# Four graph layers on one core: layer 3's second projection split into high and low halves and taken head by head, normalisations finished on ScalarE, PSUM banks shared anew, all engine orders rewritten

## The chip, the cores and the metric

The kernel runs on one core of a Trainium2 chip. Its metric is the device time of one launch in microseconds (us). The cores' engines are TensorE (PE, with its weight loads as PEld), VectorE (DVE), ScalarE (ACT), GpSimd (POOL) and SyncE (SP), which here only issues DMAs. Each engine runs its own instructions in program order and waits on semaphores for the others.

## The reference

32 graphs of 256 nodes with 256 features, in fp32, pass through four layers over one adjacency matrix; behind each, x becomes layernorm(x + layer(x)).

- Layer 0: attention with 8 heads of 32 features; the scores are masked by adj, then softmax, values and an output projection.
- Layer 1: `deg * (x Wi + b) + adj (x Wj)`.
- Layer 2: one graph attention head. A score is leaky(e_src[i] + e_dst[j]), masked, softmax, times `x W`.
- Layer 3: four graph attention heads of 256 features, each followed by elu; the four results side by side (1024 features, "h") are multiplied by `W_out` (1024 x 256), one more graph attention head works on that product, then elu, a feed-forward pair with relu, an addition, a layernorm with gamma and beta, and the outer residual with the last layernorm.

## The kernel before, in words

A graph is 256 nodes, held as two chunks of 128 partitions, so nearly every tile is 128 x 2 x 256 floats, one PSUM bank. The work of a graph is cut into steps named by stream and step: stream a is layer 0, b layers 1 and 2, c layer 3 up to the product with `W_out`, d the rest. `TABLE` gives each step a place on every engine that takes part (the columns are PE, DVE, ACT, POOL, SP). A place is `100 * delay + rank`: in iteration i of a loop over 32 graphs plus 5 more iterations, the engine runs the step for graph i - delay, and the ranks (0 to 58) order the steps within the iteration. Up to six graphs are so under way at once, and each engine's instruction stream is this fixed order. The loop body is one `Fori` for iterations 5 to 31 (to 30 on SP); the five iterations ahead and the five behind are written out with the steps of missing graphs left out. "Fill" is used below for the first five iterations, "drain" for the last five.

Number formats set what a matmul costs. An fp32 product (`product`, L458, and the join, L652) shows two records for a matmul. A split product (`split_product` L467, `wide_product` L545) uses fp32r operands: each factor is a high half (the value as fp32r) and a low half (the rest), and three matmuls high x high, high x low, low x high are summed in PSUM, each one record. The high half is written by ScalarE out of PSUM (`copy`, L740), the low half by VectorE out of the same bank less the high half (for instance L1128, L1142).

The join (`c_join` on PE, L652) waits for all four heads, then multiplies the 128 x 1024 activations `c_hT` by `w5` (1024 x 258: `W_out` and two folded columns for the next attention), 8 matmuls into bk_d for the first 128 nodes and 8 into bk_cm for the others. VectorE copies bk_d to `c_h2`, ScalarE bk_cm.

The eight banks are bk_at (layer 0's transposes, and k), bk_as (q, v, layer 0's scores), bk_ao (its mix and output projection), bk_b, bk_cs (layer 3's scores, and the transpose of x3), bk_ct (its transposes, f and f1), bk_cm (wh, mixes, half of the join) and bk_d (stream d, half of the join).

A normalisation: VectorE runs bn_stats and bn_aggr (L982, L986), POOL adds eps and takes the power -1/2 (`power`, L1230, L1232), VectorE applies `(x - mean) * rstd` in two tensor_scalars (L995): norm0, norm1, norm2 and norm4. Norm3 applies itself with gamma (L1180, L1187).

A head of layer 0: PE scores (2 matmuls), VectorE masks and takes the minimum (L1018), ScalarE exponentials (L768), VectorE reciprocal, POOL divides (L1270), PE transposes four blocks (L451), ScalarE copies. For q and k, 24 small DMAs a graph, issued by SP (L416), lay the three halves one above the other (`a_qs`, `a_ks`) before scores 0 of the graph may start.

PE's order before, by rank (step and head; a to d are the streams): b mix, a s1, c m1, a s2, b out, c t3, a t0, c m2, a s3, b x, a t1, a out, c m3, a s4, a t2, b z0, a s5, a t3, **join**, a s6, a mix0, c x, b z1, a s7, a t4, c f, d scores, c wh0, c f1, c s0, a q, a t5, c wh1, d turn, c s1, b near, a t6, d mix, a t7, c s2, c wh2, a k, a mix1, a v, c t0, d x, c wh3, d ffn1, b scores, c t1, c s3, c m0, d ffn2, b turn, c t2, a s0. (s scores, t turn, m mix.) A "turn" is four 128 x 128 transposes.

## Time and profile before

| | |
|---|---|
| median of three runs | 1811.95 us (1811.08 to 1812.72) |
| the profiled execution | 1813.51 us, its span 1811.7 us |
| PE busy | 1694.1 us (94%), 11024 matmul records |
| PEld busy | 1481.7 us (82%) |
| VectorE busy | 1462.4 us (81%) |
| ScalarE busy | 1175.9 us (65%) |
| POOL busy | 975.7 us (54%) |
| chain that ended last | PE 88%, VectorE 6%, ScalarE 2%, issue 2% |
| TensorE clock granted, mean | 0.963 of full speed |

A busy share of an engine counts its recorded instructions; a matmul's record runs on for some 0.16 us after the next one has started, so the pace of PE is read from the starts and not from the durations. The chain is the work followed back from the last instruction.

### The profile page before, as it was taken

What the parts mean: (1) busy time and instruction counts of PE and PEld (TensorE: products, weight loads), DVE (VectorE), ACT (ScalarE), POOL (GpSimd) and SP (SyncE); (2) the same over time, 40 slices, a digit from 0 to 9 for tenths busy, and PEclk for the clock granted to TensorE, in tenths of its full rate; (3) what the DMA queues carried; (4) which work ended last, traced back from release to release, by engine and by line L of the source; (5) the groups of instructions that cost most, each with busy time, mean ns of one, the idle gap of its engine ahead of it and who ended that gap; (6) DMA issues with size and microseconds to landing.
All of it is one profiled execution on the core that took longest, in us unless ns stands there. A gap on an engine that the chain in (4) does not pass through costs nothing.

```text
span 1811.7 us, 39040 instructions
## 1 busy us (share of the span) xinstructions
PE 1694.1 (94%) x11024; PEld 1481.7 (82%) x11024; DVE 1462.4 (81%) x5056; ACT 1175.9 (65%) x3244; POOL 975.7 (54%) x1647
## 2 busy tenths in 40 slices
PE   5567999999999999999999999999999999999875
PEld 4445889888888888888888888888888888887763
DVE  4455788888888888888888888888888888888763
ACT  4434678766676678666676677666677677664441
POOL 2243466556655566566655566566655566554331
PEclk6678999999999999999999999999999999999987
DMA  7211111222111112222111112222111112100000
GB/s 212 52 47 45 36 49 48 52 52 52 43 39 39 41 47 51 52 52 52 42 39 41 41 46 52 52 52 52 41 39 41 41 46 52 47 13 7 7 7 12
DMA packets 69736, 82.97 MB, mean 46 GB/s; under 512 B 14784, under 2 KB 44864, under 8 KB 69568
## 3 DMA queue, kind: packets, MB, share of 16 engines
q1 hardware_dynamic: 69120, 81.72, 17.6%
q10 hardware_dynamic: 576, 0.79, 0.2%
q8 instruction: 17, 0.28, 0.1%
q14 instruction: 23, 0.19, 0.0%
HBM read 23.73 MB, written 8.39 MB: 18 GB/s over the span
## 4 chain that ended last, share of the span: by engine, by line
PE 88%; DVE 6%; ACT 2%; issue 2%; SPq 1%; POOL 1%; DMA 1%; DVEq 0%; POOLq 0%; ACTq 0%
PE bk_cm L467 10%; PE bk_cm L545 9%; PE bk_d L458 9%; PE bk_b L458 6%; PE bk_at L451 6%; PE bk_d L652 6%; PE bk_cm L652 6%; PE bk_as L467 5%; PE bk_b L545 5%; PE bk_as L508 4%; PE bk_ct L451 3%; PE bk_ao L526 3%; PE bk_ao L458 3%; PE bk_at L467 3%; PE bk_d L451 2%
## 5 line engine op out<-in xcount | busy, mean ns | idle before, releaser
L1270 POOL TENSOR_SCALAR a_p<-a_p,a_inv 128x256 f32<-128x256 f32 x512 | 283.3, 566 | 178.3 <-DVE a_inv L1032 178.2
L1018 DVE CUSTOM_DVE_ANT_0 a_s<-bk_as,neg 128x256 f32<-128x256 f32 x512 | 196.3, 421 | 135.4 <-PE bk_as L508 112.2
L768 ACT ACTIVATE a_p<-a_s,a_max 128x256 f32<-128x256 f32 x512 | 254.5, 500 | 32.2 <-DVE a_max L1018 23.8
L1270 POOL TENSOR_SCALAR c_p<-c_p,c_inv 128x256 f32<-128x256 f32 x256 | 132.2, 528 | 247.4 <-DVE c_inv L1138 247.4
L451 PE MATMUL bk_at<-ident,a_p 128*128 128x128 f32 x1024 | 159.5, 279 | 14.7 <-ACT a_pT L740 9.6
L740 ACT ACTIVATE a_pT<-bk_at 128x512 f32<-128x512 f32 x256 | 151.7, 592 | 31.3 <-PE bk_at L451 29.0
L1280 POOL TENSOR_SCALAR c_nf<-neg,c_f 128x256 f32<-128x256 f32 x256 | 137.8, 553 | 58.4 <-DVE c_f L1123 58.4
L740 ACT ACTIVATE x3T_h<-bk_cs 128x512 fp32r<-128x512 f32 x32 | 19.1, 598 | 223.0 <-PE bk_cs L451 223.0
L782 ACT ACTIVATE c_p<-c_s,c_nm 128x256 f32<-128x256 f32 x320 | 158.6, 500 | 6.0 <-DVE c_s L1086 6.0
L467 PE MATMUL bk_cm<-c_pT_h,wh_h 128*128 128x256 f32 x512 | 152.4, 298 | 7.2 <-DVE c_hT L1147 7.2
L508 PE MATMUL bk_as<-a_ks,a_qs 96*128 96x256 f32 x512 | 125.0, 327 | 36.3 <-DMA a_ks<-a_kl 13.5
L467 PE MATMUL bk_cm<-c_pT_l,wh_h 128*128 128x256 f32 x512 | 145.2, 284 | 0.0
L467 PE MATMUL bk_cm<-c_pT_h,wh_l 128*128 128x256 f32 x512 | 145.0, 283 | 0.0
L451 PEld LDWEIGHTS bk_at<-ident,a_p 128*128 128x128 f32 x1024 | 122.8, 143 | 22.0 <-ACT a_pT L740 15.2
L508 PEld LDWEIGHTS bk_as<-a_ks,a_qs 96*128 96x128 f32 x512 | 91.6, 201 | 50.9 <-issue 26.6
L652 PE MATMUL bk_d<-w,c_hT 128*128 128x258 f32 x512 | 122.2, 393 | 5.5 <-DVE c_hT L1147 5.5
L1230 POOL TENSOR_TENSOR norm_ve<-norm_mv,eps 128x2 f32<-128x2 f32 x160 | 35.3, 221 | 169.1 <-DVE norm_mv L986 169.1
L740 ACT ACTIVATE c_pT_h<-bk_ct 128x512 fp32r<-128x512 f32 x128 | 76.0, 594 | 76.7 <-PE bk_ct L451 73.9
L1232 POOL TENSOR_TENSOR norm_rstd<-norm_ve,minus_half 128x2 f32<-128x2 f32 x160 | 112.6, 704 | 12.5
L1086 DVE SCALAR_TENSOR_TENSOR c_s<-c_s 128x512 f32<-128x512 f32 x160 | 117.1, 732 | 0.0
L652 PE MATMUL bk_cm<-w,c_hT 128*128 128x258 f32 x512 | 116.8, 380 | 0.0
L1081 DVE CUSTOM_DVE_ANT_0 c_s<-bk_cs,c_nf 128x256 f32<-128x256 f32 x256 | 96.8, 415 | 24.6 <-POOL c_nf L1280 23.8
(203 smaller groups left out, 5516.8 us busy)
## 6 DMA issues: line engine op xcount, KB each, us to landing
a_qs<-a_qh SPq DMA_DIRECT2D x256, 64.0 KB, 2.0
a_ks<-a_kh SPq DMA_DIRECT2D x248, 64.0 KB, 2.0
a_xT<-in_xT_dram SPq DMA_DIRECT2D x32, 256.0 KB, 2.7
a_x<-in_x_dram SPq DMA_DIRECT2D x32, 256.0 KB, 2.9
a_qs<-a_ql SPq DMA_DIRECT2D x128, 64.0 KB, 2.0
out_dram<-c_out SPq DMA_DIRECT2D x32, 256.0 KB, 2.2
a_ks<-a_kl SPq DMA_DIRECT2D x124, 64.0 KB, 2.0
c_hT<-in_a_dram SPq DMA_DIRECT2D x1, 1024.0 KB, 7.1
```

The costliest lines, as they stand in the source:

```text
L451: last = pe.transpose(dst[:, c, r * P:(r + 1) * P], src[:, r, c * P:(c + 1) * P], ident[:])
L458: last = pe.matmul(dst[:, m, :], lhsT[:, k, m * P:(m + 1) * P], rhs[:, k, :], start=(k == 0), stop=(k == chunks - 1))
L467: last = pe.matmul(dst[:, m, :], a[:, k, m * P:(m + 1) * P], b[:, k, :], start=(n == 0), stop=(n == 2 * len(pairs) - 1))
L508: last = pe.matmul(bk_as[:, m, :], a_qs[:, h % HG, h // HG, m * P:(m + 1) * P], a_ks[:, h % HG, h // HG, :], start=True, stop=True)
L545: last = pe.matmul(flat, a[:, k, m * P:(m + 1) * P], b[:, k, :, :].rearrange("p a b -> p (a b)"), start=(n == 0), stop=(n == 2 * len(pairs ...
L652: last = pe.matmul(flat, c_hT[:, k, m * P:(m + 1) * P], w5[:, k, :], start=(k == 0), stop=(k == HC - 1))
L740: act.activation(dst, src, ACT.Copy).then_inc(done.sem, 1)
L768: last = act.activation(a_p[:, h % 2, m, :], a_s[:, h % 2, m, :], ACT.Exp, bias=a_max[:, h % 2, m:m + 1], scale=-1.0, accum_out=a_sum[:, h ...
L782: last = act.activation(p[:, m, :], s[:, m, :], ACT.Exp, bias=nm[:, m:m + 1], scale=-1.0, accum_out=total[:, m:m + 1])
L1018: last = dve.tensor_tensor_reduce(a_s[:, h % 2, m, :], bk_as[:, m, :], neg[:, m, :], -SCALE, HUGE, ALU.add, ALU.min, a_max[:, h % 2, m:m + 1])
L1270: last = pool.tensor_scalar(p[:, m, :], p[:, m, :], inv[:, m:m + 1], 1.0, ALU.mult, ALU.mult)
L1280: last = pool.tensor_scalar(nf[:, m, :], neg[:, m, :], f1(m), 1.0, ALU.add, ALU.mult)
```

## The change

- The join is split. `w5` becomes `w5_h` and `w5_l`. After each head's mix VectorE writes elu to `c_el`, ScalarE copies it to fp32r (`el`), VectorE subtracts (`el`), and PE adds that head's share at once: 12 fp32r matmuls with 258 columns, accumulating over the heads in two banks of their own. Step `h2` reads them out when head 3 has been added.
- Norm0, norm1, norm2 and norm4 are applied on ScalarE as `x * rstd + nb` (two activations each); POOL computes nb = -mean * rstd in two more small instructions in every `power`, norm3's too.
- Banks: bk_ao is gone, layer 0's mix and output projection use bk_at; k moves from bk_at to bk_as; bk_cs is gone, layer 3's scores and the transpose of x3 use bk_ct. The two banks freed hold the join's sums. The waits follow the banks.
- `a_x` is gone: x is loaded straight into `a_res` and the bias is added in place, so the load of the next graph waits for norm0's end and no longer for the addition. `c_p` is the same tile as `c_s`, `b_p` the same as `b_s`. `a_oT` is copied in two halves. Several set-up tiles lie elsewhere; the loads for stream c are 19 DMAs and wait for more of the set-up.
- All places in `TABLE` are new. The delays: out of layer 0 211 to 128 on PE, norm0 237 (DVE) to 205 (ACT), x of b 309 to 241, x of c 421 to 353, x of d 545 to 530, ffn2 552 to 542, q 30 to 6.

PE's order after, by rank: a mix0, c s0, a s7, **join2**, c wh0, c s1, a q, a t4, b near, **join3**, c wh1, d scores, a t5, a k, c t0, c wh2, a t6, a v, c s2, d turn, c wh3, a t7, c t1, d mix, b scores, a mix1, c s3, c m0, a out, b turn, d x, c t2, a s0, b mix, c m1, a s1, b out, a s2, d ffn1, a s3, a t0, b x, d ffn2, c t3, a s4, a t1, c m2, b z0, **join0**, a t2, **join1**, a s5, a t3, c x, c m3, a s6, c f, b z1, c f1.

```diff
-        ("join", 0, 518, 458, 519, 500, None),
+        ("norm", 0, None, None, 205, None, None),
+        ("el", 0, None, 431, 435, None, None),
+        ("el", 1, None, 444, 447, None, None),
+        ("el", 2, None, 456, 457, None, None),
+        ("el", 3, None, 503, 506, None, None),
+        ("join", 0, 448, None, None, None, None),
+        ("join", 1, 450, None, None, None, None),
+        ("join", 2, 503, None, None, None, None),
+        ("join", 3, 509, None, None, None, None),
+        ("h2", 0, None, 509, 512, 505, None),
+        ("norm4", 0, None, None, 556, None, 503),
...
-        bk_at, bk_as, bk_ao = bank("bk_at"), bank("bk_as"), bank("bk_ao")
+        bk_at, bk_as = bank("bk_at"), bank("bk_as")
         bk_b = bank("bk_b")
-        bk_cs, bk_ct, bk_cm = bank("bk_cs"), bank("bk_ct"), bank("bk_cm")
+        bk_ct, bk_cm = bank("bk_ct"), bank("bk_cm")
+        bk_h2 = [bank("bk_h2_0"), bank("bk_h2_1")]
         bk_d = bank("bk_d")
...
             def load_next(g, h):
...
-                sp.wait_ge(a_res_set.sem, a_res_set.at(g))
-                sp.dma_start(a_x[:], graph_rows(x, g + 1)).then_inc(x_loaded.sem, 16)
+                sp.wait_ge(n0.done.sem, n0.done.at(g))
+                sp.dma_start(a_res[:], graph_rows(x, g + 1)).then_inc(x_loaded.sem, 16)
...
             def ak(g, _):
-                pe.wait_ge(xT_low_set.sem, xT_low_set.at(g))
-                pe.wait_ge(pT_set.sem, pT_set.at(g, -1))
-                split_product(bk_at, (wk_h, wk_l), (a_xT_h, a_xT_l)).then_inc(k_in.sem, 1)
+                pe.wait_ge(ql_set.sem, ql_set.at(g))
+                split_product(bk_as, (wk_h, wk_l), (a_xT_h, a_xT_l)).then_inc(k_in.sem, 1)
             def av(g, _):
-                pe.wait_ge(ql_set.sem, ql_set.at(g))
+                pe.wait_ge(kl_set.sem, kl_set.at(g))
                 split_product(bk_as, (a_xT_h, a_xT_l), (wv_h, wv_l)).then_inc(v_in.sem, 1)
...
             def a_turn(g, h):
-                if h > 0:
+                if h == 0:
+                    pe.wait_ge(n0.in_ready.sem, n0.in_ready.at(g, -1))
+                elif h % HG == 0:
+                    pe.wait_ge(oT_set.sem, oT_set.at(g, h // HG - 1))
+                else:
                     pe.wait_ge(pT_set.sem, pT_set.at(g, h - 1))
                 pe.wait_ge(pn_set.sem, pn_set.at(g, h))
                 turn(bk_at, a_p[:, h % 2]).then_inc(pT_in.sem, 1)
             def a_mix(g, c):
-                if c == 0:
-                    pe.wait_ge(n0.in_ready.sem, n0.in_ready.at(g, -1))
                 pe.wait_ge(pT_set.sem, pT_set.at(g, c * HG + HG - 1))
...
             def cx(g, _):
                 pe.wait_ge(n2.done.sem, n2.done.at(g))
-                pe.wait_ge(cs_set.sem, cs_set.at(g, -1))
-                turn(bk_cs, x3).then_inc(cxT_in.sem, 1)
+                pe.wait_ge(cpT_set.sem, cpT_set.at(g, -1))
+                turn(bk_ct, x3).then_inc(cxT_in.sem, 1)
             def cf(g, _):
                 pe.wait_ge(x3T_low_set.sem, x3T_low_set.at(g))
-                pe.wait_ge(cpT_set.sem, cpT_set.at(g, -1))
...
             def c_scores(g, h):
                 if h == 0:
-                    pe.wait_ge(rows_set.sem, rows_set.at(g))
-                pe.wait_ge(cs_set.sem, cs_set.at(g, h - 1))
-                pe.matmul(bk_cs[:, 0, :], row_of[:, h, :], c_rows[:], start=True, stop=True).then_inc(cs_in.sem, 1)
+                    pe.wait_ge(cf_set.sem, cf_set.at(g))
+                elif h == 1:
+                    pe.wait_ge(cs_set.sem, cs_set.at(g, 0))
+                else:
+                    pe.wait_ge(cpT_set.sem, cpT_set.at(g, h - 2))
+                pe.matmul(bk_ct[:, 0, :], row_of[:, h, :], c_rows[:], start=True, stop=True).then_inc(cs_in.sem, 1)
             def c_turn(g, h):
-                if h > 0:
+                if h < H3 - 1:
+                    pe.wait_ge(cs_set.sem, cs_set.at(g, h + 1))
+                else:
                     pe.wait_ge(cpT_set.sem, cpT_set.at(g, h - 1))
                 pe.wait_ge(cpn_set.sem, cpn_set.at(g, h))
                 turn(bk_ct, c_p[:, h % 2]).then_inc(cpT_in.sem, 1)
...
-            def c_join(g, _):
-                pe.wait_ge(ch_set.sem, ch_set.at(g))
-                pe.wait_ge(n3.in_ready.sem, n3.in_ready.at(g, -1))
-                for m, dst in enumerate((bk_d, bk_cm)):
+            def c_join(g, h):
+
+                if h == 0:
+                    pe.wait_ge(h2a_set.sem, h2a_set.at(g, -1))
+                    pe.wait_ge(h2b_set.sem, h2b_set.at(g, -1))
+                pe.wait_ge(hT_set.sem, hT_set.at(g, h))
+                parts = [(k, a, b) for k in range(DC) for a, b in ((c_hT_h, w5_h), (c_hT_h, w5_l), (c_hT_l, w5_h))]
+                for m, dst in enumerate(bk_h2):
                     flat = dst[:, :, :].rearrange("p a b -> p (a b)")[:, 0:D + 2]
-                    for k in range(HC):
-                        last = pe.matmul(flat, c_hT[:, k, m * P:(m + 1) * P], w5[:, k, :],
-                                         start=(k == 0), stop=(k == HC - 1))
+                    for n, (k, a, b) in enumerate(parts):
+                        last = pe.matmul(flat, a[:, h % 2, k, m * P:(m + 1) * P], b[:, h * DC + k, :],
+                                         start=(h == 0 and n == 0), stop=(h == H3 - 1 and n == len(parts) - 1))
                 last.then_inc(h2_in.sem, 1)
             def d_scores(g, _):
                 pe.wait_ge(h2a_set.sem, h2a_set.at(g))
                 pe.wait_ge(h2b_set.sem, h2b_set.at(g))
+                pe.wait_ge(n3.in_ready.sem, n3.in_ready.at(g, -1))
...
+            def a_mix(g, c):
+                act.wait_ge(ao_in.sem, ao_in.at(g, -1))
+                copy(a_oT[:, c, :], bk_at[:, c, :], o_in, o_in.at(g, c), oT_set)
+
+            def a_mix_first(g, c):
...
-                act.activation(c_e[:, 0], bk_cm[:], ACT.Relu, scale=-1.0).then_inc(cr_set.sem, 1)
+                act.wait_ge(ch_set.sem, ch_set.at(g, h - 1))
+                act.activation(c_e[:], bk_cm[:], ACT.Relu, scale=-1.0).then_inc(cr_set.sem, 1)
                 act.wait_ge(cr_set.sem, cr_set.at(g, h))
-                act.activation(c_e[:, 1], c_e[:, 0], ACT.Exp, scale=-1.0).then_inc(ce_set.sem, 1)
+                act.activation(c_e[:], c_e[:], ACT.Exp, scale=-1.0).then_inc(ce_set.sem, 1)
+
+            def c_el_(g, h):
+
+                act.wait_ge(h2_in.sem, h2_in.at(g, h - 2))
+                copy(c_hT_h[:, h % 2], c_el[:], ch_set, ch_set.at(g, h), hT_high_set)
...
+
+            def norm_apply(n, g, src, dst, *free):
+
+                act.wait_ge(n.powers_ready.sem, n.powers_ready.at(g))
+                for sig, value in free:
+                    act.wait_ge(sig.sem, value)
+                for m in range(NC):
+                    last = act.activation(dst[:, m, :], src[:, m, :], ACT.Identity, bias=n.nb[:, m:m + 1], scale=n.rstd[:, m:m + 1])
+                last.then_inc(n.done.sem, 1)
...
             def c_mix_(g, h):
                 dve.wait_ge(ce_set.sem, ce_set.at(g, h))
-                dve.scalar_tensor_tensor(c_hT[:, h * DC:(h + 1) * DC, :], c_e[:, 1], -1.0, bk_cm[:], ALU.add, ALU.max)\
+                dve.wait_ge(hT_set.sem, hT_set.at(g, h - 1))
+                dve.scalar_tensor_tensor(c_el[:], c_e[:], -1.0, bk_cm[:], ALU.add, ALU.max)\
                     .then_inc(ch_set.sem, 1)
-            def c_join(g, _):
+            def c_el_(g, h):
+                dve.wait_ge(hT_high_set.sem, hT_high_set.at(g, h))
+                dve.tensor_tensor(c_hT_l[:, h % 2], c_el[:], c_hT_h[:, h % 2].bitcast(F32), ALU.subtract).then_inc(hT_set.sem, 1)
+
+            def c_h2_(g, _):
                 dve.wait_ge(h2_in.sem, h2_in.at(g))
-                dve.tensor_copy(c_h2[:, 0, :], bk_d[:, :, :].rearrange("p a b -> p (a b)")[:, 0:D + 2]).then_inc(h2a_set.sem, 1)
+                dve.tensor_copy(c_h2[:, 0, :], bk_h2[0][:, :, :].rearrange("p a b -> p (a b)")[:, 0:D + 2]).then_inc(h2a_set.sem, 1)
...
             def power(n):
                 def step(g, _):
-                    pool.wait_ge(n.mv_ready.sem, n.mv_ready.at(g))
-                    pool.tensor_tensor(n.ve[:], n.mv[:, :, 1], eps[:], ALU.add).then_inc(n.ve_ready.sem, 1)
-                    pool.wait_ge(n.ve_ready.sem, n.ve_ready.at(g))
-                    pool.tensor_tensor(n.rstd[:], n.ve[:], minus_half[:], ALU.pow).then_inc(n.rstd_ready.sem, 1)
+                    pool.wait_ge(n.sums_ready.sem, n.sums_ready.at(g))
+                    pool.tensor_tensor(n.ve[:], n.mv[:, :, 1], eps[:], ALU.add).then_inc(n.powers_ready.sem, 1)
+                    pool.wait_ge(n.powers_ready.sem, n.powers_ready.at(g, 0))
+                    pool.tensor_tensor(n.rstd[:], n.ve[:], minus_half[:], ALU.pow).then_inc(n.powers_ready.sem, 1)
+                    wait_apart(pool, (n.powers_ready, n.powers_ready.at(g, 1)))
+                    for m in range(NC):
+                        last = pool.tensor_scalar(n.nb[:, m:m + 1], n.mv[:, m, 0:1], n.rstd[:, m:m + 1], -1.0, ALU.mult, ALU.mult)
+                    last.then_inc(n.powers_ready.sem, 1)
                 return step
```

## Rows read from the trace of the kernel before

**Rows 1.** Busy time in stretches: us, busy us of each engine, clock, DMA share.
```profile
212.40:1589.60 1377.20, 1377.01 (x9290) 1222.33 (x9289) 1200.75 (x4176) 979.85 (x2727) 819.20 (x1375) 1.00 0.18 46
0.00:212.40 212.40, 138.30 (x787) 111.54 (x788) 111.37 (x434) 102.52 (x283) 75.25 (x133) 0.78 0.31 83
1589.60:1811.70 222.10, 178.83 (x951) 147.84 (x949) 150.28 (x448) 93.51 (x236) 81.24 (x140) 0.91 0.03 9
```
**Rows 2.** The chain that ended last, the join's pieces: start, us, what.
```profile
263.52 3.49 PE bk_d L652 x16
...
1538.67 3.49 PE bk_d L652 x16
...
1772.07 5.64 PE bk_d L652 x16
1777.70 3.50 PE bk_cm L652 x16
```
**Rows 3.** Timeline of PE round the join: start, us, engine, line, instruction.
```profile
926.45 3.65 PE L652 MATMUL bk_d<-w,c_hT 128*128 128x258 f32 x16
929.94 3.65 PE L652 MATMUL bk_cm<-w,c_hT 128*128 128x258 f32 x16
933.24 0.58 PE L508 MATMUL bk_as<-a_ks,a_qs 96*128 96x256 f32 x2
```
**Rows 4.** Timeline of PE, first instruction of each step in one stretch.
```profile
900.61 0.39 PE L467 MATMUL bk_as<-wv_h,a_xT_h 128*128 128x256 f32 x1
...
902.15 0.60 PE L451 MATMUL bk_ct<-ident,c_p 128*128 128x128 f32 x4
902.58 0.60 PE L451 MATMUL bk_d<-ident,c_o 128*128 128x128 f32 x4
902.94 0.48 PE L545 MATMUL bk_cm<-w_h,x3T_h 128*128 128x512 f32 x1
...
904.42 1.89 PE L458 MATMUL bk_d<-c_s,wf 128*128 128x256 f32 x8
...
907.15 0.28 PE L467 MATMUL bk_cm<-c_pT_h,wh_h 128*128 128x256 f32 x1
...
908.58 1.89 PE L458 MATMUL bk_d<-wf,c_pT 128*128 128x256 f32 x8
```
**Rows 5.** Groups by line on VectorE and POOL: count, busy us, mean ns, idle before.
```profile
L995 DVE TENSOR_SCALAR x<-b_t,norm_mv,norm_rstd 128x256 f32<-128x256 f32 x128 | 54.2, 463 | 1.8 <-POOL norm_rstd L1232 1.1 <-POOL c_res L1309 0.7
L995 DVE TENSOR_SCALAR c_out<-c_o,norm_mv,norm_rstd 128x256 f32<-128x256 f32 x64 | 35.7, 598 | 4.3 <-POOL norm_rstd L1232 4.3
L995 DVE TENSOR_SCALAR x<-a_res,norm_mv,norm_rstd 128x256 f32<-128x256 f32 x64 | 28.3, 486 | 0.0
L1086 DVE SCALAR_TENSOR_TENSOR c_s<-c_s 128x512 f32<-128x512 f32 x160 | 117.1, 732 | 0.0
L1230 POOL TENSOR_TENSOR norm_ve<-norm_mv,eps 128x2 f32<-128x2 f32 x160 | 35.3, 221 | 169.1 <-DVE norm_mv L986 169.1
L1265 POOL TENSOR_TENSOR a_res<-a_x,attn_bias 128x512 f32<-128x512 f32 x32 | 41.2, 1288 | 0.7 <-DVE x L995 0.7
```
**Rows 6.** Groups by line on ScalarE.
```profile
L768 ACT ACTIVATE a_p<-a_s,a_max 128x256 f32<-128x256 f32 x512 | 254.5, 500 | 32.2 <-DVE a_max L1018 23.8 <-PE bk_at L451 8.2
L740 ACT ACTIVATE a_xT_h<-a_xT 128x512 fp32r<-128x512 f32 x32 | 19.9, 621 | 0.0
```
**Rows 7.** Timeline of all engines: k leaves PE, ScalarE and VectorE follow.
```profile
1001.46 0.28 PE L467 MATMUL bk_at<-a_xT_h,wk_l 128*128 128x256 f32 x1
...
1001.82 0.82 ACT L750 ACTIVATE a_kh<-bk_at,bkc 128x256 fp32r<-128x256 f32 x2
...
1002.68 0.88 DVE L1004 SCALAR_TENSOR_TENSOR a_kl<-bk_at,bkc,a_kh 128x256 fp32r<-128x256 f32 x2
```
**Rows 8.** Timeline of SP's queue: the first and the last stacking DMAs of a graph.
```profile
995.99 2.42 SPq L416 DMA_DIRECT2D a_qs<-a_qh  x4
...
1008.59 2.49 SPq L416 DMA_DIRECT2D a_ks<-a_kl  x4
```

More of the change, by code:

```diff
@@ L167, in overtaken @@
         return places[early] + 100 <= places[late]
-    assert not overtaken(DVE, "mix", "norm4") and not overtaken(DVE, "scores", "norm3")
+    assert not overtaken(DVE, "scores", "norm3")
     assert not overtaken(DVE, "turn", "ffn2")
@@ L1011, in ak @@
             def ak(g, _):
-                low(a_kl, bk_at, bkc, a_kh, kh_set, g, kl_set)
+                low(a_kl, bk_as, bkc, a_kh, kh_set, g, kl_set)
             def a_scores(g, h):
```

348 lines of the change are left out of this document (179 added, 169 removed).

## The prediction

> **What bounds the kernel now.** I read first the busy time in stretches. Between the first join and the last one of the loop body PE is busy 1377.01 of 1377.20 us at full clock; VectorE has 1200.75, ScalarE 979.85, POOL 819.20 [rows 1]. So 76% of the time is one steady stretch in which PE never runs dry; ahead of it lie 212.4 us of fill with PE busy 65%, behind it 222.1 us of drain with PE busy 81%. Next the chain that ended last. The join's first half stands in it at 263.52 and, 25 graphs on, at 1538.67 us [rows 2]: 1275.15 / 25 = 51.01 us a graph. In that stretch the time is the sum of PE's steps, and the other engines matter only where they let PE run dry. Per graph they are busy 1200.75 / 27 = 44.5 us (VectorE), 36.3 (ScalarE) and 30.3 (POOL) of those 51.
>
> **The join.** Its two halves start at 926.45 and 929.94 and the next step at 933.24 [rows 3]: 3.49 + 3.30 = 6.79 us of PE a graph. After, it is 4 steps of 12 fp32r matmuls with 258 columns. The nearest steps are the 12-matmul products with 256 columns: 907.15 to 908.58 = 1.43 us behind an fp32r step, 900.61 to 902.15 = 1.54 us behind an fp32 one [rows 4]. By the new order joins 0, 2 and 3 follow fp32r steps and join 1 a turn, with 258/256 on top: 3 x 1.44 + 1.55 = 5.87 us. Saved: 0.92 us a graph. Bounds: all four at 1.44 save 1.03, all four at 1.55 save 0.59. That 258 columns cost as 256 do is not shown by a row; the other end is a matmul at the fp32 pace of 6.79 / 16 = 0.42 us, 48 x 0.42 = 20.4 us, and I take the near end since operands and record kind are those of the products.
>
> **The other PE steps** keep their counts and sizes. What changes is who stands behind whom: an fp32r step behind an fp32 one is 0.11 us dearer (1.54 against 1.43), and a turn is 0.43 ahead of another turn and 0.36 ahead of an fp32r step [rows 4]. Counting in both orders gives 15 entries into fp32r before and 15 after, and 11 against 12 fp32 pairs: +0.07 at most, taken as 0. Steady period: 51.01 - 0.92 = 50.09 us.
>
> **Work moved between the other engines, per graph.** VectorE loses the normalisations' last steps, (54.2 + 35.7 + 28.3) / 32 = 3.69 us, and gains four subtractions 128x512. Both inputs lie in SBUF, as in the 0.732 us row of L1086 [rows 5]: 2.93 us. It lands at 44.5 - 0.8 = 43.7 of 50.1 us. ScalarE gains 8 activations at 0.50, 4 copies at 0.62 and at most 0.38 for the copy in halves (2 x 0.50 - 0.62) [rows 6]: 6.9 us, so 43.2 of 50.1. POOL gains 10 small instructions near 0.22 us [rows 5]: 32.5 us. All stay under PE's sum; the cover is 6.4 us on VectorE, 6.9 on ScalarE. If it were gone, PE would wait at the hand-overs below.
>
> A POOL pass over a tile takes 1.29 us [rows 5]. On VectorE the same tensor_scalar with the same shape has means of 463, 486 and 598 ns [rows 5], so something holds VectorE up at times. The Trainium skill's page "SBUF — State Buffer" ("Who interferes with whom") says that a VectorE instruction with two SBUF inputs and a GpSimd one that reads SBUF lock each other out for the whole instruction. By that rule each new subtraction may sit out a POOL pass, 4 x 1.29 = 5.2 us a graph: VectorE at 48.9 of 50.1 us, still under PE. The trace agrees as far as these means go; the rule speaks against the change and feeds the slower rival.
>
> **Shared banks: the new waits.** With 6 working banks where 8 were, a step must wait until the step ahead in its bank is read out. Each hand-over has to fit under the PE steps between. (1) k to v, both now in bk_as. k's last matmul starts at 1001.46, the next could start at 1001.58; ScalarE writes 1001.82 to 1002.64, VectorE 1002.68 to 1003.56 [rows 7]: 2.0 us. Between lie two turns and wh2. From 902.94 to 904.42 a wh step is 1.48 us [rows 4], so 0.43 + 1.48 + 0.44 = 2.35; spare 0.3. (2) x of c to f, now in bk_ct: the same path, 0.6 (L740 kind) + 0.7 (VectorE) + 0.3 for hops = 1.6, under mix 3 and scores 6, 1.43 + 0.3; spare 0.1 to 0.2. (3) ffn1 to ffn2: two halves on ScalarE, 0.85 + 0.3, under scores 3, a turn and x of b, 0.3 + 0.43 + 0.44 = 1.17; spare 0. (4) Mix and output projection in bk_at: mix 1 to output has c s3 and c m0 between, 1.6 us, for a copy of at most 0.5. Queued behind a late hand-over on VectorE are the score passes of both streams, and PE waits for those. Each is free by its own numbers, with spares of 0 to 0.3; queueing could cost between 0 and about 1.5 us a graph. I take 0.05: VectorE idles 6.4 us a graph, the distance to the row in which PE lost 0.2 us in 27 graphs [rows 1] is small, and for 27 graphs that is 1.4 us.
>
> **DMAs.** The stacking of q and k keeps SP from 995.99 to 1011.08, 24 issues in 15.1 us [rows 8], and the last must land before scores 0. From q's start that is q 1.43, the copies 2.0 and 15.1 = 18.5 us and the landing; in the new order the 25 steps between q and scores 0 make 22 to 23 us by the paces above. The landing may take 3.5 us until scores 0 waits; I cost it at nothing. The x load moves behind norm0's end; SP is then held until ScalarE's rank 5, ahead of q's copies at rank 9, and behind it stand only the xT load and q's stacking, so it costs nothing. If ScalarE ran late there, the stacking and scores 0 would move with it, one for one.
>
> **Fill and drain.** The fill is bound by the chain through the stacking and a head's round trip, neither of which changes: 212.4 us taken over. In the drain the last graph's join costs 5.64 + 3.50 = 9.14 us on the chain [rows 2]; after, its last quarter stands there, behind a copy and a subtraction: 0.62 + 0.73 + 0.2 for hops + 1.5 to 3.0 (at 2.4 or at 1.2 GHz; the same 16 records take 5.64 us here and 3.49 in the steady stretch) = 3.1 to 4.6. Saved 4.5 to 6.0, I take 5.3. The four joins before it save 0 to 0.92 each, together 2. Against this a graph's way is longer in the new table: from q to ffn2 5 iterations and 22 of 56 ranks before, 5 and 36 of 59 after, 0.22 iteration more. At the drain's pace that is 0 (the steps left out thin the iterations) to 11 us; I take 7.
>
> **Sum,** against the profiled execution's own span: 1811.7 - 27 x 0.92 (24.8) + 1.4 - 5.3 - 2 + 7 = 1788.0 us. Outside the span lie 1813.51 - 1811.7 = 1.8 us, and that execution was 1.6 above the median of the runs shown, so 1788 us.
>
> **The rivals.**
> - *A, forecast (0.58):* PE stays the bound with a period of 49.9 to 50.3. 1777 to 1801 with the drain's bounds.
> - *B, slower than before (0.17): VectorE's queue becomes the bound by the shared banks.* Place: the score passes and low halves that now hand bk_as and bk_ct on. For it: spares near 0 in three places, two engines at 86 to 87% where one was. Against it: VectorE's load falls. It decides from 24.8 + 0.3 - 1.4, about 23.7 us over 27 graphs, that is 0.9 us of waits more a graph; with 1.5 more in all places, 1788 + 27 x 1.5 = 1828 us.
> - *C, waits eat the gain in part (0.12):* 0.4 to 0.9 us a graph, 1799 to 1812, at 0.6: 1804 us. Same rows as B.
> - *D, better (0.12):* the join's first steps fill holes in the drain, the longer way costs nothing and the fill shortens as scores 0 to 6 move into the first iteration: 1788 - 7 - 8 = 1773 us; 8 is a fill iteration, 212.4 / 5 = 42.5 us, by 0.2.
> - *E, the change doesn't do what it says (0.01):* 258 columns run at the fp32 pace, 20.4 - 6.8 = 13.6 us a graph more, 1811.7 + 32 x 13.6 = 2247 us.
>
> **How the numbers follow.** The predicted time is A's, 1788. A measurement tells 0.2%, 3.6 us. Faster by more than that: all of A and D and most of C (0.08): 0.78. Within: the rest of C and the edge of B, 0.06. Slower: 0.16. The range leaves out a little of D and B's upper part: 1770 to 1818; A's own is 1777 to 1801.
>
> **What would show it.** Period from join to join 50.1 us, with PE busy all of it. Four join steps of 1.43 to 1.55. VectorE 87%, ScalarE 86%, POOL 65% in the steady stretch. No row of waits of PE on VectorE there; rows "bk_as" or "bk_ct" waiting for VectorE would mean B or C, waits on the DMA of a_ks a stacking that ran out. The last join step to the end some 33 us. The prediction is wrong if the period is above 50.5 or the time outside the steady stretch moves by more than 12 us.

## The result, and the profile after

| | before | after |
|---|---|---|
| median of five runs | 1812.27 us (1811.08 to 1812.72) | 1801.4 us (1799.53 to 1804.15) |
| ratio, 95% interval | | 0.9942 (0.9927 to 0.9956) |
| span of the profiled execution | 1811.7 us | 1797.7 us |

The change brings 0.6%; 1788 us had been forecast, 1.3% less than before. To find the missing 13 us I go by one landmark: the turn of c_o, a step of TensorE that both kernels have once a graph in bank bk_d. Its first and its 27th start, from the timeline of PE, the kernel before and then the changed one:

```profile
239.46 0.60 PE L451 MATMUL bk_d<-ident,c_o 128*128 128x128 f32 x4
...
1565.70 0.60 PE L451 MATMUL bk_d<-ident,c_o 128*128 128x128 f32 x4
```
```profile
245.91 0.60 PE L470 MATMUL bk_d<-ident,c_o 128*128 128x128 f32 x4
...
1562.53 0.60 PE L470 MATMUL bk_d<-ident,c_o 128*128 128x128 f32 x4
```

This cuts the spans in three. Up to graph 0: 239.46 and 245.91, 6.5 us later. The 26 periods: 1326.2 and 1316.6, that is 51.01 and 50.64 us a graph, 9.6 us less where 0.92 x 26 = 24 us had been forecast. From there to the end: 246.0 and 235.2, 10.8 us less. 6.5 - 9.6 - 10.8 = -14.0, the difference of the spans. The loss against the forecast is in the steady stretch. There, the windows of the changed kernel (columns as in [rows 1]):

```profile
239.00:1302.40 1063.40, 1052.65 (x7561) 946.23 (x7561) 916.60 (x3174) 893.54 (x2394) 689.30 (x1281) 1.00 0.18 47
```
The same stretch of the kernel before:
```profile
239.00:1302.40 1063.40, 1063.25 (x7167) 944.13 (x7166) 929.28 (x3234) 757.36 (x2106) 633.19 (x1061) 1.00 0.18 46
```

TensorE was idle for 0.15 us in 21 graphs and now is for 10.75. The other engines are where they were expected: VectorE 86%, ScalarE 84%, POOL 65%. On the page of the changed kernel the chain that ended last is no longer TensorE's alone (88% before):

```profile
PE 63%; POOL 12%; DVE 11%; issue 8%; ACT 3%; SPq 1%; DMA 0%; POOLq 0%; DVEq 0%; ACTq 0%
```

The join itself did what was forecast. PE's timeline round two of its four steps; each step is 12 records some 0.12 us apart, of which the first is shown, and the last two rows are two turns behind the second join step:

```profile
1071.10 0.28 PE L680 MATMUL bk_h<-w_h,c_hT_h 128*128 128x258 f32 x1
...
1072.53 0.60 PE L470 MATMUL bk_at<-ident,a_p 128*128 128x128 f32 x4
1072.89 0.36 PE L680 MATMUL bk_h<-w_h,c_hT_h 128*128 128x258 f32 x1
...
1074.42 0.40 PE L526 MATMUL bk_as<-a_ks,a_qs 96*128 96x256 f32 x2
1074.65 0.60 PE L470 MATMUL bk_at<-ident,a_p 128*128 128x128 f32 x4
1075.63 0.65 PE L470 MATMUL bk_ct<-ident,x 128*128 128x128 f32 x4 [0.37 <-ACT x L933]
```

1.43 and 1.53 here, 1.44 for each of the other two: 5.84 us for 6.79 before [rows 3]. But the turn that starts at 1074.65 takes until 1075.63, 0.98 us instead of 0.44: the step behind it, x of c, waits for ScalarE's normalisation. The waits of PE and ScalarE over the stretch 240 to 1580 (us in total, times, longest):

```profile
PE bk_ct L470 <- ACT x L933: 9.8, 26, 0.4
```
```profile
ACT x L933 <- POOL c_res L1364: 15.0, 26, 0.6
```

And ScalarE waits for POOL. x is written over its last value, so the residual c_res of the graph before must have been made from it. POOL's timeline of that time, with the row of ScalarE that follows:

```profile
1069.44 0.64 POOL L1283 TENSOR_TENSOR norm_ve<-norm_mv,eps 128x2 f32<-128x2 f32 x1
1070.15 0.91 POOL L1285 TENSOR_TENSOR norm_rstd<-norm_ve,minus_half 128x2 f32<-128x2 f32 x1
1071.27 0.85 POOL L1288 TENSOR_SCALAR norm_nb<-norm_mv,norm_rstd 128x1 f32<-128x1 f32 x2 [0.21 <-POOL norm_rstd L1285]
1072.10 0.94 POOL L1326 TENSOR_SCALAR a_p<-a_p,a_inv 128x256 f32<-128x256 f32 x2
1073.00 1.29 POOL L1364 TENSOR_TENSOR c_res<-x,betar 128x512 f32<-128x512 f32 x1
...
1074.40 1.09 ACT L933 ACTIVATE x<-b_t,norm_nb,norm_rstd 128x256 f32<-128x256 f32 x2 [0.57 <-POOL c_res L1364]
...
1076.67 0.50 POOL L1288 TENSOR_SCALAR norm_nb<-norm_mv,norm_rstd 128x1 f32<-128x1 f32 x2 [0.21 <-POOL norm_rstd L1285]
```

The first three rows are norm 3's powers. Its nb (third row) is read by nobody: norm 3's last step stayed on VectorE, which uses the mean and rstd. The change gave every norm an nb. The last row, from further down POOL's queue, is norm 4's nb, which ScalarE does use.

A second place stands 5 us on. PE's timeline:

```profile
1080.15 0.39 PE L632 MATMUL bk_ct<-col_of,c_rows 128*128 128x4 f32 x2
1080.67 1.07 PE L546 MATMUL bk_at<-a_pT,a_v 128*32 128x256 f32 x16
```

The step f1, two matmuls of four columns each, takes 0.52 us from its start to the next step's; in the kernel before it took 0.14. PEld waits in it for c_rows 26 times, 11.7 us in all. ScalarE's copy for c_rows starts only at 1079.28, VectorE's subtraction behind it (L1167) ends at 1080.10, 0.05 us ahead of f1. In ScalarE's queue the copy stands behind norm 4's last step, which starts at 1077.28 after 0.31 us of waiting for norm 4's nb:

```profile
PEld bk_ct L632 <- DVE c_rows L1167: 11.7, 26, 0.5
```
```profile
1078.80 0.58 ACT L768 ACTIVATE a_pT<-bk_at 128x512 f32<-128x512 f32 x1
1079.28 0.37 ACT L768 ACTIVATE c_rows<-bk_ct 128x256 fp32r<-128x256 f32 x1
```

So my theory after the result (T1): two hand-overs, each behind a queue of another engine that works in order, hold TensorE up by about 0.54 and 0.3 to 0.5 us a graph. The rivals: ScalarE, at 84%, is late in general (T2), or the loss is spread over the transitions of the new order (T3).

### The profile page after: what moved, and what is told of

The parts are those of the page before. It is cut to its first block, busy times and chain, and to the rows that moved or that the text cites. A ratio compares the mean times of both kernels' runs of the same rounds, so it can differ in the third digit from the quotient of the medians.

```text
span 1797.7 us, 41647 instructions
## 1 busy us (share of the span) xinstructions
PE 1661.5 (92%) x11536; PEld 1470.9 (82%) x11536; DVE 1432.6 (80%) x4934; ACT 1376.3 (77%) x3664; POOL 1054.2 (59%) x1967
## 4 chain that ended last, share of the span: by engine, by line
PE 63%; POOL 12%; DVE 11%; issue 8%; ACT 3%; SPq 1%; DMA 0%; POOLq 0%; DVEq 0%; ACTq 0%
PE bk_cm L565 9%; PE bk_as L486 8%; PE bk_cm L486 7%; PE bk_h L680 5%; PE bk_d L477 4%; POOL a_p L1326 4%; PE bk_b L477 4%; PE bk_at L546 4%; PE bk_at L470 3%; PE bk_ct L470 3%; PE bk_at L477 3%; POOL norm_rstd L1285 3%; DVE a_s L1079 3%; PE bk_b L565 2%; POOL c_res L1364 2%
## 5 line engine op out<-in xcount | busy, mean ns | idle before, releaser
L1326 POOL TENSOR_SCALAR c_s<-c_s,c_inv 128x256 f32<-128x256 f32 x256 | 121.2, 487 | 183.4 <-DVE c_inv L1188 183.4
L1336 POOL TENSOR_SCALAR c_nf<-neg,c_f 128x256 f32<-128x256 f32 x256 | 119.7, 485 | 137.2 <-DVE c_f L1172 137.2
L1283 POOL TENSOR_TENSOR norm_ve<-norm_mv,eps 128x2 f32<-128x2 f32 x160 | 59.7, 373 | 170.8 <-DVE norm_mv L1058 170.7
L680 PE MATMUL bk_h<-w_h,c_hT_h 128*128 128x258 f32 x512 | 148.1, 289 | 2.2 <-DVE c_hT_l L1203 2.2
L816 ACT ACTIVATE c_s<-c_s,c_nm 128x256 f32<-128x256 f32 x256 | 127.4, 503 | 27.8 <-DVE c_s L1140 27.8
L680 PE MATMUL bk_h<-w_l,c_hT_h 128*128 128x258 f32 x512 | 145.2, 284 | 0.0
L680 PE MATMUL bk_h<-w_h,c_hT_l 128*128 128x258 f32 x512 | 144.6, 283 | 0.0
L1135 DVE CUSTOM_DVE_ANT_0 c_s<-bk_ct,c_nf 128x256 f32<-128x256 f32 x256 | 97.5, 418 | 29.0 <-PE bk_ct L652 27.4
L1288 POOL TENSOR_SCALAR norm_nb<-norm_mv,norm_rstd 128x1 f32<-128x1 f32 x320 | 97.0, 319 | 33.2 <-POOL norm_rstd L1285 33.2
L1140 DVE SCALAR_TENSOR_TENSOR c_s<-c_s 128x512 f32<-128x512 f32 x160 | 110.4, 690 | 0.0
```

Of the source, the lines that this page charges most:

```text
L680: last = pe.matmul(flat, a[:, h % 2, k, m * P:(m + 1) * P], b[:, h * DC + k, :], start=(h == 0 and n == 0), stop=(h == H3 - 1 and n == len ...
L816: last = act.activation(p[:, m, :], s[:, m, :], ACT.Exp, bias=nm[:, m:m + 1], scale=-1.0, accum_out=total[:, m:m + 1])
L1326: last = pool.tensor_scalar(p[:, m, :], p[:, m, :], inv[:, m:m + 1], 1.0, ALU.mult, ALU.mult)
```

## The experiments

Periods are the mean of the landmark's first 26 distances in the profiled execution; times are medians, with the ratio to the kernel before as it ran beside them (1810.8 to 1812.3 us). All of them:

| run | built on | period, us | time, us | ratio (95%) |
|---|---|---|---|---|
| before | | 51.01 | 1812.27 | |
| after | | 50.64 | 1801.40 | 0.9942 (0.9927 to 0.9956) |
| e1 no nb for norm 3 | after | 50.17 | 1790.85 | 0.9883 (0.9868 to 0.9897) |
| e2 c_res first | after | 50.69 | 1802.87 | 0.9949 (0.9935 to 0.9963) |
| e3 both | after | 50.76 | 1803.77 | 0.9957 (0.9944 to 0.9969) |
| e4 f1's follower | after | 50.84 | 1803.85 | 0.9959 (0.9947 to 0.9971) |
| e7 norm 2 on VectorE | after | 51.20 | 1820.25 | 1.0052 (1.0036 to 1.0069) |
| e11 c_rows early | after | 50.18 | 1792.29 | 0.9881 (0.9863 to 0.9899) |
| e10 = e1 + e11 | after | 49.76 | 1777.70 | 0.9806 (0.9789 to 0.9822) |
| e8 join alone | before | 50.65 | 1800.27 | 0.9940 (0.9924 to 0.9956) |
| e14 two changes of place | before | 51.03 | 1812.47 | 1.0000 (0.9989 to 1.0011) |
| e13 = e8 + e14 | before | 50.04 | 1777.61 | 0.9814 (0.9797 to 0.9830) |
| e9 norms alone | before | 52.93 | 1869.38 | 1.0314 (1.0294 to 1.0333) |
| e12 the same, placed later | before | 52.77 | 1863.87 | 1.0282 (1.0265 to 1.0299) |

**The turn of x.** e1 takes away POOL's two unused instructions:

```diff
-                self.powers_ready = signal(f"{name}_powers_ready", 3)
+                self.powers_ready = signal(f"{name}_powers_ready", 2 if name == "norm3" else 3)
...
+                    if n is n3:
+                        return
                     wait_apart(pool, (n.powers_ready, n.powers_ready.at(g, 1)))
```

> The changed kernel, with the two small POOL instructions left out that make norm 3's nb, which nothing reads. Theory T1 (PE waits 0.54 us a graph at the turn of x because POOL's queue power 3, divide, residual c_res holds norm 2 on ScalarE): the two took 0.85 us and the wait ahead of them 0.21, so c_res ends 1.06 us earlier, ScalarE's idle 0.57 us ahead of norm 2 and PE's wait of 0.54 go: period 50.64 to 50.1, 27 x 0.54 = 15 us less, 1787. Theory T2 (ScalarE, 84% busy, is late by its own queue): norm 2 starts no earlier, 1801. Theory T3 (the 0.55 us a graph is spread over the orders' transitions and the port that VectorE and POOL share): two instructions less on POOL give 0 to 3 us, 1798 to 1801.

The period fell by 0.47 us, where 0.54 had been expected, and the time by 10.5. The edit touches neither ScalarE nor TensorE, yet TensorE's waits for x are gone (no such row is left). POOL's and ScalarE's timelines:

```profile
1067.25 1.28 POOL L1366 TENSOR_TENSOR c_res<-x,betar 128x512 f32<-128x512 f32 x1 [0.43 <-DVE c_o L1243]
...
1068.65 1.10 ACT L933 ACTIVATE x<-b_t,norm_nb,norm_rstd 128x256 f32<-128x256 f32 x2
```

c_res now waits itself, 0.43 us for VectorE, and norm 2 waits for nothing. An edit of POOL alone gave this, so T2 and T3 are out as its explanation. That the 0.47 us are the wait for x is not shown by it: the same edit brings norm 4's nb forward too, and e2 tells the two apart.

e2 changes two of POOL's places, so that c_res no longer stands behind a divide:

```diff
-        ("normalise", 3, None, 45, None, 21, None),
+        ("normalise", 3, None, 45, None, 22, None),
-        ("res", 0, None, None, None, 422, None),
+        ("res", 0, None, None, None, 421, None),
```

> The changed kernel, with POOL's residual c_res placed ahead of the divide of layer 0's head 3 (they change places). T1: c_res ends 0.94 us (one divide) earlier, the 0.54 us at the turn of x goes, the divide comes 1.29 us later and PE's turn 3, that stands ahead of the turn of x, may now wait: with 1074.65 for that turn and the divide's new end at 1074.3 it does not. 1787 to 1790. T2: no change, 1801. T3: no change, 1801.

> Both edits at once: norm 3's nb left out and c_res ahead of the divide of head 3. T1: one wait can go only once, so no more than by either alone: 1787, the period 50.1, and the turn of x no longer waits for norm 2. T2 and T3: 1798 to 1801.

Both missed: 1803 and 1804 us. In e2 the wait of TensorE at x did go, and another took its place. The waits of e2 over 240 to 1580:

```profile
PEld bk_ct L632 <- DVE c_rows L1167: 28.9, 26, 1.2
...
ACT c_out L933 <- POOL norm_nb L1288: 25.2, 26, 1.0
```

So the wait for x alone is worth nothing. The swap makes x earlier and leaves POOL's way to norm 4's nb as long as it was: from norm 3's first power (1069.44) to the end of norm 4's nb (1077.17) 7.73 us in the changed kernel, and in e2 7.79:

```profile
1070.42 0.63 POOL L1283 TENSOR_TENSOR norm_ve<-norm_mv,eps 128x2 f32<-128x2 f32 x1
...
1077.71 0.50 POOL L1288 TENSOR_SCALAR norm_nb<-norm_mv,norm_rstd 128x1 f32<-128x1 f32 x2 [0.21 <-POOL norm_rstd L1285]
```

ScalarE now comes to norm 4's last step sooner and waits there 1.0 us a graph instead of 0.3, and three places behind it stands the copy for c_rows, which TensorE's f1 needs. In e3 the same place is reached by another way, its waits say:

```profile
POOL c_res L1366 <- DVE c_o L1243: 30.4, 26, 1.2
ACT c_out L933 <- POOL norm_nb L1290: 27.2, 26, 1.1
```

With nb gone c_res reaches the head of POOL's queue 1.2 us before VectorE has let go of its last value, and the divide that could have run in that time stands behind it. Norm 4's nb ends 7.89 us behind norm 3's first power, against 7.31 in e1. I had followed one consumer of POOL's queue; it has two, and only taking work out serves both.

**f1.** e4 puts three other steps between f1 and mix 0, on TensorE alone (the first number behind the step's index):

```diff
-        ("mix", 0, 100, None, 104, 107, 104),
-        ("scores", 7, 102, 100, 115, None, None),
+        ("mix", 0, 103, None, 104, 107, 104),
+        ("scores", 7, 100, 100, 115, None, None),
...
-        ("scores", 0, 401, 401, 407, None, None),
+        ("scores", 0, 402, 401, 407, None, None),
...
-        ("join", 2, 503, None, None, None, None),
+        ("join", 2, 501, None, None, None, None),
```

> The changed kernel, with another order on TensorE alone at four places: after the step f1 (two matmuls of 4 columns) come layer 0's scores 7, join 2 and layer 3's scores 0, and layer 0's mix 0, which followed f1, comes after these. T1's second part (f1 takes 0.50 us from its start to the next step's where before it took 0.14, as it waits for c_rows and stands ahead of a step of 16 matmuls of 32 rows): if the follower is to blame, 0.2 to 0.36 us a graph go, 6 to 10 us, 1791 to 1795; if the late c_rows on ScalarE is, nothing goes, 1801. T3, that any order of steps costs about the same: 1801. A loss of up to 0.3 us a graph (1809) if join 2 or scores 7 now come before their operands.

f1 kept its 0.52 us with another follower:

```profile
1081.29 0.38 PE L632 MATMUL bk_ct<-col_of,c_rows 128*128 128x4 f32 x2
1081.81 0.38 PE L526 MATMUL bk_as<-a_ks,a_qs 96*128 96x256 f32 x1
```

So it was not the follower. The period is 0.20 us longer than in the changed kernel; what in the new order costs that is left open. e10 makes c_rows earlier instead, by two of ScalarE's places, on top of e1:

```diff
-        ("turn", 3, 52, None, 58, None, None),
+        ("turn", 3, 52, None, 59, None, None),
-        ("f", 0, 356, 355, 359, None, None),
+        ("f", 0, 356, 355, 358, None, None),
```

> The changed kernel without norm 3's unused nb (that alone took 1801 to 1791), and with the copy of c_rows on ScalarE ahead of the copy of layer 0's turn 3 (they change places), for TensorE's f1 waits for c_rows: 1074.40 after a z1 of 1.59 us that takes 1.40 where nothing follows late. T1's second part (the lateness of c_rows costs TensorE 0.2 us ahead of f1 and 0.3 in it): c_rows comes 0.48 us earlier, 0.2 to 0.5 us a graph less: 1777 to 1786. If the 0.48 us of f1 are its own (weights loaded in the open whatever comes before) and only the wait goes, 1786 to 1788. T3: 1791.

PE's timeline of e10:

```profile
1017.42 0.28 PE L632 MATMUL bk_ct<-col_of,c_rows 128*128 128x4 f32 x2
1017.62 0.42 PE L546 MATMUL bk_at<-a_pT,a_v 128*32 128x256 f32 x4
```

f1 takes 0.20 us, the step ahead of it 1.41 where it took 1.59 in e1, and the time is 1777.7 us. The windows of e10 show TensorE without an idle moment again:

```profile
239.00:1302.40 1063.40, 1063.40 (x7687) 965.20 (x7687) 948.14 (x3232) 906.35 (x2435) 671.64 (x1254) 1.00 0.18 48
```

e11 is the same swap with the unused nb kept:

> The changed kernel with only the copy of c_rows ahead of the copy of turn 3 on ScalarE, and norm 3's nb kept. T1 (two separate waits of TensorE, at the turn of x for norm 2 and at f1 for c_rows): the second goes (without nb it was worth 0.46 us a graph), the first stays (0.54): period 50.2 to 50.3, 1788 to 1792. If both are one chain whose later end decides, little goes: 1797 to 1801.

0.46 us of period by the swap alone, 0.47 by the nb alone, 0.88 by both. The sum looks like two separate waits, but e2 forbids that reading, since taking one of them away gave nothing. The places of all these runs, in us behind the start of norm 3's first power on POOL (medians of 24 graphs):

| | after | e2 | e3 | e1 | e11 | e10 |
|---|---|---|---|---|---|---|
| c_res starts on POOL | 3.56 | 2.70 | 2.81 | 3.15 | 3.56 | 3.14 |
| TensorE's turn of x starts | 6.19 | 5.65 | 5.67 | 5.79 | 6.19 | 5.78 |
| norm 4's nb ends on POOL | 7.73 | 7.79 | 7.89 | 7.31 | 7.73 | 7.31 |
| copy for c_rows starts | 9.84 | 9.91 | 10.00 | 9.43 | 9.37 | 8.95 |
| f1 starts | 10.71 | 10.78 | 10.88 | 10.30 | 10.54 | 10.12 |
| f1 takes | 0.52 | 0.48 | 0.48 | 0.48 | 0.22 | 0.21 |

Two ways lead from the same stretch of POOL's queue to f1, and the later one sets the time: over c_res, x and TensorE's own steps (f1 4.3 us behind the turn of x, in e10 and e11), and over norm 4's nb, ScalarE's queue and c_rows (f1 3.0 us behind the end of nb, in the first four runs). In the changed kernel the second is the later. Shortening the first alone gives nothing (e2); shortening the second alone gives 0.46 until the first sets the time (e11); the unused nb lies on both, so taking it out serves both (e1, and the last 0.42 of e10). For the second way ScalarE's queue counts as much as POOL's: T2 had a part of the truth there.

**Norm 2 back on VectorE.** In e7 the step is VectorE's again:

```diff
-        ("norm2", 0, None, None, 353, None, None),
+        ("norm2", 0, None, 350, None, None, None),
...
+                    last = dve.tensor_scalar(x3[:, m, :], b_y2[:, m, :], n2.mv[:, m, 0:1], n2.rstd[:, m:m + 1],
+                                             ALU.subtract, ALU.mult)
```

> The changed kernel with one of its four normalisations back where it was: norm 2's last step on VectorE again (from rstd and the mean), ahead of x3T's low half. T1 (what holds norm 2 is POOL's queue: power 3 with its unused nb, divide, c_res): nothing gained, for c_res still ends at 1074.24; VectorE's queue now waits there, 0 to 0.3 us a graph lost: 1801 to 1810. T2 (ScalarE's queue is what is late): its 1.09 us go from ScalarE and the waits of TensorE fall by 0.3 to 0.5 us a graph: 1787 to 1793. T3: within 3 us of 1801.

1820 us, worse than any of the theories had it. TensorE's wait for x grew:

```profile
PE bk_ct L470 <- DVE x L1160: 35.4, 26, 1.4
```

T2 would have had a gain. T1 had the sign, but neither the size nor the reason. In the period of the row below c_res ends at 1033.94, and VectorE is busy with other passes from 1032.83 without a gap until norm 2:

```profile
1035.40 0.73 DVE L1160 TENSOR_SCALAR x<-b_t,norm_mv,norm_rstd 128x256 f32<-128x256 f32 x2
```

So norm 2 stood 1.46 us behind c_res in VectorE's queue, and TensorE waited for that. The run therefore says little of ScalarE's queue.

**The join alone, in the old order.**

```diff
-                        last = pe.matmul(flat, c_hT[:, k, m * P:(m + 1) * P], w5[:, k, :],
-                                         start=(k == 0), stop=(k == HC - 1))
+                        for part in range(3):
+                            w = w3_h[:, part % DC, :, :].rearrange("p a b -> p (a b)")[:, 0:D + 2]
+                            last = pe.matmul(flat, wh_h[:, k % DC, k // DC, m * P:(m + 1) * P], w,
+                                             start=(k == 0 and part == 0), stop=(k == HC - 1 and part == 2))
```

> The kernel before, with the join alone changed and in its old single place: 48 matmuls of 258 columns in fp32r instead of 16 in fp32. To leave every other engine and the memory as they were, the 48 read halves that are there already (wh_h and w3_h) instead of the join's operands, so the output is not the reference's; nothing is rounded or subtracted for them. The step of my sum (6.79 to 5.87 us, on a TensorE that is the bound): the period falls by 0.92 from 51.01 to 50.09 and the time by some 25 + 5 to 6 us at the last join: 1781 to 1787, ratio 0.983 to 0.986. If instead the old order has no room either (T3: the other engines take back what TensorE gives), the ratio is 0.99 to 1.00. T1 agrees with the first.

This is the run that I learnt most from: T1 missed, and T3's ratio of 0.99 to 1.00 came. The join took 2.96 + 2.88 = 5.84 us and the step behind it 0.33 instead of 0.51, so TensorE was ready for the next thing 1.13 us earlier, and the period fell by 0.36 only. Nothing of the new order, the banks or ScalarE's work is in this kernel. Its timeline of PE:

```profile
928.28 1.07 PE L526 MATMUL bk_ao<-a_pT,a_v 128*32 128x256 f32 x16
929.67 0.65 PE L451 MATMUL bk_cs<-ident,x 128*128 128x128 f32 x4 [0.31 <-DVE x L997]
930.53 0.50 PE L545 MATMUL bk_b<-w_h,x1T_h 128*128 128x512 f32 x1 [0.21 <-DVE b_z_l L1056]
```

And what the kernel before had at this place, on PE, POOL and VectorE:

```profile
934.75 0.66 PE L451 MATMUL bk_cs<-ident,x 128*128 128x128 f32 x4
935.17 0.48 PE L545 MATMUL bk_b<-w_h,x1T_h 128*128 128x512 f32 x1
```
```profile
931.39 1.27 POOL L1309 TENSOR_TENSOR c_res<-x,betar 128x512 f32<-128x512 f32 x1
```
```profile
932.73 0.40 DVE L995 TENSOR_SCALAR c_out<-c_o,norm_mv,norm_rstd 128x256 f32<-128x256 f32 x1
933.05 0.73 DVE L995 TENSOR_SCALAR x<-b_t,norm_mv,norm_rstd 128x256 f32<-128x256 f32 x2
933.91 0.48 DVE L1053 SCALAR_TENSOR_TENSOR b_t<-bk_b,deg,b_res 128x256 f32<-128x256 f32 x1
934.31 0.41 DVE L1054 TENSOR_TENSOR b_z_l<-bk_b,b_z_h 128x256 fp32r<-128x256 f32 x1
```

x ends at 933.78, its reader on TensorE starts at 934.75: 0.97 us of slack. b_z_l ends at 934.72, its reader starts at 935.17: 0.45 us. No row of waits shows a slack, for nobody waits; a join that is 1.13 us faster uses it up, and what comes out, 0.36, is near the smaller slack. It comes nearer still with the hand-over itself taken off: where TensorE does wait, in e8, its z 1 starts 0.05 us behind the end of b_z_l (930.48), which leaves 0.40 to spare.

What both wait for in e8 is VectorE's queue. The chain that ended last, in e8, and POOL's c_res beside it:

```profile
927.87 0.77 DVE c_out L997 x2
...
928.80 0.73 DVE x L997 x2
...
930.53 1.66 PE bk_b L545 x6
```
```profile
927.13 1.28 POOL L1311 TENSOR_TENSOR c_res<-x,betar 128x512 f32<-128x512 f32 x1
```

c_res ends at 928.41 and is not on that chain; norm 4's last step is, straight ahead of norm 2. With norm 4 out of the way alone, norm 2 could start at 927.87 and would meet c_res. e13 adds to e8 two changes of place (its expectation counts three, norm 2 and z 0 apart): c_res ahead of norm 4's power on POOL, and norm 4's last step behind norm 2 and z 0 on VectorE; e14 has them without the join. Which of the two gives how much, no run separates:

```diff
+        ("res", 0, None, None, None, 423, None),
-        ("norm4", 0, None, 555, None, None, 504),
+        ("norm4", 0, None, 557, None, None, 504),
...
             def c_join(g, _):
-                c_residual(g)
```

> The kernel before with the join alone in fp32r (48 matmuls on halves that are there already, so the output is not the reference's), which alone took the period from 51.01 to 50.63 and the time by 10.5 us, and now with three places more: POOL's c_res ahead of norm 4's power, VectorE's norm 2 and z 0 ahead of norm 4's last step. Theory T1 for the old order (the other 0.54 us a graph stood on POOL's c_res, VectorE's norm 4, norm 2, z 0, one behind another, for which TensorE waits at the turn of x, 0.39, and at z 1, 0.44): c_res comes 2 us earlier and norm 4 (1.08 us) leaves the way, both waits go, the period is 50.09 and the time 14 us less, 1783 to 1788. The rival (the 0.54 are TensorE's own, by the steps' succession): 1800.

> The kernel before with the same three places and the join as it was, in fp32. T1: TensorE waits nowhere in the kernel before, its turn of x starts 0.97 us behind the end of norm 2, so to bring norm 2 forward gives nothing: 1811, within 3 us. If it gives more than 5 us, TensorE was not the bound before.

e13 is at 50.04 us a graph and 1777.6 us, 5 us better than T1's range, e14 at no change at all: the same edit is worth 0 us in one kernel and 22.7 us in the other. By the landmark 15.7 of it lie in the 26 periods, near T1's 14, 2.6 ahead of the first (239.79 to 237.18) and 4.3 behind the last. The last part does not need the faster join: e14 too is 3.9 us shorter there than the kernel before (246.00 to 242.12), and its first landmark comes 3.0 later (239.46 to 242.47), which cancels it. The time ahead of the first landmark moves by 2 to 3 us in both directions in these runs, and I have no cause for that.

**The norms alone, in the old order.** ScalarE does the last steps as in the changed kernel, POOL makes nb; the places in ScalarE's order, in e9:

```diff
-        ("norm", 0, None, 237, None, None, None),
+        ("norm", 0, None, None, 252, None, None),
-        ("norm1", 0, None, 319, None, None, None),
+        ("norm1", 0, None, None, 336, None, None),
-        ("norm2", 0, None, 356, None, None, None),
+        ("norm2", 0, None, None, 416, None, None),
```

> The kernel before, with another part of the change alone: the last steps of norms 0, 1 and 2 go to ScalarE, with nb made on POOL (norm 4 stays on VectorE). T1: in the old order c_res has a slack of some 20 TensorE steps, so nothing new is late and TensorE (88% of the chain) stays the bound: 1812, within 3 us. T2 (moving the norms to ScalarE makes its queue late): 0.2 to 0.5 us a graph slower, 1817 to 1826. T3: 1812 to 1820.

And e12, with norm 2 at 417:

> The kernel before with norms 0, 1 and 2 on ScalarE as in e9, but norm 2 one place later in ScalarE's order, behind the copy of z 0's high half, where the engine stands idle 6.9 us in the kernel before. e9 lost 57 us with ScalarE waiting 5.2 us a graph at norm 2 for c_res while that copy was queued behind it. If this wait in front of a queue was all, the copy is in time again and the loss goes: 1808 to 1817. T2 (ScalarE's load itself, 36 to 41 us a graph): still 0.3 us a graph or more above, over 1820.

e9 came 43 us above the highest forecast, and e12 47 above the one that saw the queue in front of norm 2 as all; only T2's open "over 1820" holds it. e9's ScalarE stood 5.2 us a graph in front of norm 2; in e12 it stood 4.9, with the copy of z 0 ahead of it, and 5.5 us of the 57 came back. The steps of e12 against those of before show the rest in pieces: +0.38 from the turn of x to z 1, +0.39 from d's mix to the turn behind it, +0.49 at the spread in bank b, 0.05 to 0.16 at five more, 1.7 us in all. The second, on PE's timeline of e12, is a divide that is late:

```profile
919.17 1.89 PE L459 MATMUL bk_d<-c_h,c_pT 128*128 128x256 f32 x8
921.30 0.44 PE L452 MATMUL bk_at<-ident,a_p 128*128 128x128 f32 x2 [0.24 <-POOL a_p L1285]
```

So the norms on ScalarE are dear in these places of an order laid out for VectorE. The queue in front of norm 2 does not explain 52 us, and T2's load does not either: ScalarE is busy 74% of e12's steady stretch, and 84% of the changed kernel's. Which of the three norms costs how much I did not separate, and the cause stays open.

## Why the prediction missed

- **The join, 0.92 us a graph:** right. 5.84 us for 5.87, the 258 columns ran at the pace of 256. The case of the fp32 pace is out.
- **The busy times:** right on the whole. Per graph VectorE 43.7 us (43.7 forecast), ScalarE 42.6 (43.2), POOL 32.8 (32.5).
- **"Waits taken", 0.05 us a graph: this step failed**, with 0.55 measured (50.64 against 50.09), and the period is above the 50.5 that the prediction had named as its own sign of being wrong. The 0.05 was worked out from the four new hand-overs of the shared banks, and none of those is among the two that cost. What cost were two ways out of one stretch of POOL's queue: over c_res to norm 2's write over x, and over norm 4's nb and ScalarE's queue to c_rows. Taking one out gives 0 (e2) or 0.46 us a graph (e11), shortening the common stretch 0.47 (e1), both edits 0.88 (e10). That is more than the 0.55, since the period without them, 49.76, lies 0.33 under the forecast: the other steps of TensorE got cheaper by that, which I had taken as +0.07 to 0. Read from start to start in e10, against the kernel before, both z together take 2.81 for 2.96 us, b out 1.54 for 1.73, ffn1 1.54 for 1.72, while others are up to 0.1 dearer.
- **What was wrong behind it:** I read "PE busy 1377.01 of 1377.20" [rows 1] as room for the whole 0.92 us. It says that nothing is late now, and nothing of how nearly. e8 shows the same mistake without anything of the new order: 0.56 of 0.92 us went into hand-overs that had 0.97 and 0.45 us to spare. No row that I had showed the spare: the 0.7 us for "POOL c_res L1309" in [rows 5] is one single wait, ahead of the steady stretch (at 215.6 us).
- **f1**, 0.14 us before and 0.51 on the mean, is of the same kind: its operand came late (with c_rows early it takes 0.20 in e10). [rows 4] gave paces of steps whose operands were in time, and I carried them over to all.
- **Fill and drain:** -0.3 us forecast (7 - 5.3 - 2), -4.4 measured (6.45 - 10.83). The first landmark comes 6.5 us later; it lies at 243.8 to 249.7 in the eight profiles with the new order and at 237.2 to 242.5 in the six with the old one. In size this is the 7 put in for the longer way of a graph, but it stands in the fill and not in the drain, and no run shows that the longer way is its cause. In the drain the faster join alone gives 5.3 us in e8 (from the landmark to the end 246.0 and 240.7), over its last five joins, for which 7.3 had been put; e14's two changes of place give 3.9 without it. The rest of the 10.8 is open. From the start of the last join step to the end the changed kernel takes 34.7 us, for "some 33".
- **The rivals:** it is C, "waits eat the gain in part", in size (0.55 of its 0.4 to 0.9 us a graph), but not by its rows, which were B's banks. C's 1804 us was 3 us off; I had given it 0.12. B did not come: no bank hand-over named there waits. A row of bk_ct waiting for VectorE, the sign named for B or C, is there on PEld, but it waits for an operand, c_rows, and not for the bank.

For the sum: 1788, and 26 x 0.50 = 13.0 more in the periods (0.55 less the 0.05 taken), and 3.2 less outside them (4.4 measured; 0.3 and the 27th period's 0.9 forecast) = 1797.8 for a span of 1797.7.
